# The first image of a fused two-layer kernel: projections in a new order, and preparation work on other engines

## What was changed

For image 0 alone, the projections of tiles 0 and 1 alternate: chunk 0 of both, chunk 1 of both, and so on; then tile 2. `place` gives a projection's position, by which the bank and the engine of the grid copy are chosen, so that tile 0 is copied by ScalarE and tile 1 by VectorE. x is prepared two chunks ahead in the same loop: `first` normalises and splits chunks 0 and 1 only, and each projection of tile 1, chunk n, is followed by the work for chunk n + 2. GpSimd makes the padded kernels: it clears `ebuf` first, makes unit 0, and then alternates one `split_x` with four of a unit's 16 copies, for units 1 and 2; units 3 to 5 follow. ScalarE clears the three grids with an activation and makes `wqh`. VectorE takes 8 statistics ahead of `wql` and 8 behind it. SP loads x first, and constants and `wp` last; `wp` has a signal of its own, on which TensorE waits. SP's store of kernel unit 0 stands in `first`, those of the others between the loads of x and the stores of grids. For image 1, the statistics move to tile 2 of image 0, and mean, variance, root and normalises to places further back (`late`). The copy `id16`, which nothing reads, is gone. Images 1 to 7 keep their order.

```diff
+        def place(first, T, n):
+            return 2 * n + T if first and T < 2 else T * NCH + n
+        def order(first):
+            return sorted(((T, n) for T in range(3) for n in range(NCH)), key=lambda tn: place(first, *tn))
         def bank_of(kind, i, n=0):
-            return {"p": (i * NCH + n) % 3, ...
+            return {"p": i % 3, ...
...
             @block.sync
                 def first(sp):
-                    for dst, src in ((K.id32[:], K.ident), (K.mask8[:], K.mask), (K.headsel[:], K.hsel), (K.bias[:], K.b1)):
-                        sp.dma_start(dst, src).then_inc(const_in.sem, 16)
                     load_x(0, 0)
                     sp.dma_start(ws, K.wqkvT.rearrange("k p o -> p k o")).then_inc(w_in.sem, 16)
-                    sp.dma_start(wp[:], K.wpT[0:2].rearrange("s p o -> p s o")).then_inc(w_in.sem, 16)
-                    for n in range(1, NCH // 2):
-                        load_x(0, n)
+                    load_x(0, 1)
                     sp.dma_start(view(RF, dw_at, (25, 6), (1, 25)), K.dwf.rearrange("t p k -> p t k"))\
                         .then_inc(taps_in.sem, 16)
                     sp.dma_start(view(RF, pw_at, (D, 6), (1, D)), K.pwT.rearrange("t p o -> p t o"))\
                         .then_inc(taps_in.sem, 16)
+                    load_x(0, 2)
+                    load_x(0, 3)
+                    for dst, src in ((K.id32[:], K.ident), (K.mask8[:], K.mask), (K.headsel[:], K.hsel), (K.bias[:], K.b1)):
+                        sp.dma_start(dst, src).then_inc(const_in.sem, 16)
+                    sp.dma_start(wp[:], K.wpT[0:2].rearrange("s p o -> p s o")).then_inc(wp_in.sem, 16)
+                    store_kernels(0)
...
                 def body(sp, b, attends, more):
+                    if not attends:
+                        for n in range(NCH // 2):
+                            if more:
+                                load_x(b + 1, n)
+                            if n % 2:
+                                store_kernels(1 + n // 2)
+                        for T in range(2):
+                            store_grid(b, T, first=True)
+                            store_kernels(3 + T)
+                        store_kernels(5)
+                        store_grid(b, 2)
...
             @block.gpsimd
+                def pad_kernels(t, ax):
+                    if ax == 0:
+                        taps_of(t)
+                    if ax == 0 and t >= 2:
+                        pool.wait_ge(pad_stored[t % 2].sem, pad_stored[t % 2].at(0, BLK * (t // 2) - 1))
+                    for part, src in enumerate((w5h_at, w5l_at)):
+                        for half, col, n in ((0, ax, 4 - ax), (1, 0, ax + 1)):
+                            last = pool.tensor_scalar(
+                                view(RF16, ebuf_at[t % 2] + (ax * 2 + part) * EROW + half * EHALF + (3 * 4 + col) * D,
+                                     (4 * D, 5), (1, n * D)),
+                                view(RF16, src + half * (4 - ax) * D, (5 * D, 5), (1, n * D)), 1.0, None, ALU.mult)
+                    if ax == BLK - 1:
+                        last.then_inc(padded.sem, 1)
                 def first(pool):
+                    zero_ready.credit(pool)
+                    pool.memset(zero[:], 0.0).then_inc(zero_ready.sem, 1)
                     for s in signals:
...
-                    for g in G:
-                        pool.memset(g[:], 0.0).then_inc(zeroed.sem, 1)
+                    for at in ebuf_at:
+                        pool.memset(view(RF16, at, (1, BLK * 2 * EROW)), 0.0).then_inc(pad_zeroed.sem, 1)
                     for t in TV:
...
+                    for ax in range(BLK):
+                        pad_kernels(0, ax)
                     for n in range(NCH):
                         split_x(0, n, low=False)
-                    for at in ebuf_at:
-                        pool.memset(view(RF16, at, (1, BLK * 2 * EROW)), 0.0).then_inc(pad_zeroed.sem, 1)
+                        pad_kernels(1 + n // BLK, n % BLK)
+                    for t in range(3, 6):
+                        for ax in range(BLK):
+                            pad_kernels(t, ax)
...
             @block.scalar
+                def prepare_x(b, n):
+                    normalise(b, 2 * n)
+                    normalise(b, 2 * n + 1)
+                    x_high(b, n)
                 def first(act):
+                    act.wait_ge(zero_ready.sem, zero_ready.at(0, 0))
+                    for g in G[1:]:
+                        act.activation(g[:], view(zero, 0, (0, GRIDS)), ACT.Copy).then_inc(grids_zeroed.sem, 1)
+                    act.wait_ge(w_in.sem, w_in.at(0, 0))
+                    act.activation(wqh[:], ws, ACT.Copy, scale=SW).then_inc(w_high.sem, 1)
+                    act.activation(G[0][:], view(zero, 0, (0, GRIDS)), ACT.Copy).then_inc(grids_zeroed.sem, 1)
                     root(0)
-                    for n in range(NCH):
...
+                    for n in range(2):
+                        prepare_x(0, n)
                 def body(act, b, attends, more):
+                    late = 0 if attends else 2
+                    for i, (T, n) in enumerate(order(not attends)):
+                        write_grid(b, T, n, not attends)
+                        if not attends and T == 1 and n + 2 < NCH:
+                            prepare_x(b, n + 2)
...
-                        if more and g >= 3:
-                            normalise(b + 1, g - 3)
+                        if more and g >= 3 + late:
+                            normalise(b + 1, g - 3 - late)
...
             @block.vector
                 def first(dve):
-                    dve.wait_ge(const_in.sem, const_in.at(0, 3))
-                    nc.vector.tensor_copy(K.id16[:], K.id32[:]).then_inc(const_done.sem, 1)
-                    nc.vector.tensor_scalar(K.gavg[:], K.mask8[:], 1.0 / D, None, ALU.mult).then_inc(const_done.sem, 1)
-                    dve.wait_ge(w_in.sem, w_in.at(0, 1))
-                    nc.vector.tensor_scalar(wqh[:], ws, SW, None, ALU.mult).then_inc(w_high.sem, 1)
+                    links[:] = -1, 0
+                    for i in range(8):
+                        stats(0, i)
                     dve.wait_ge(w_high.sem, w_high.at(0, 0))
                     for kt in range(2):
                         nc.vector.scalar_tensor_tensor(wql[:, kt, :], ...
-                    for i in range(16):
+                    for i in range(8, 16):
                         stats(0, i)
                     aggregate()
+                    dve.wait_ge(const_in.sem, const_in.at(0, 3))
+                    nc.vector.tensor_scalar(K.gavg[:], K.mask8[:], 1.0 / D, None, ALU.mult).then_inc(const_done.sem, 1)
...
-                    for n in range(NCH):
+                    for n in range(2):
                         x_low(0, n, 0)
                         x_low(0, n, 1)
                 def body(dve, b, attends, more):
+                    late = 0 if attends else 2
+                    for i, (T, n) in enumerate(order(not attends)):
+                        write_grid(b, T, n, not attends)
+                        if not attends and T == 1 and n + 2 < NCH:
+                            x_low(b, n + 2, 0)
+                            x_low(b, n + 2, 1)
...
+                        if more and not attends and T == 2:
+                            stats(b + 1, 2 * n)
+                            stats(b + 1, 2 * n + 1)
-                        if not attends and i % 3 == 2 and 5 <= i < 23:
-                            pad_kernels(i // 3 - 1)
...
             @block.tensor
                 def body(pe, b, attends, more):
-                    for i in range(3 * NCH):
-                        project(b, i // NCH, i % NCH)
+                    for i, (T, n) in enumerate(order(not attends)):
+                        project(b, T, n, not attends)
```

More of the change, by code:

```diff
@@ L238, in load_x, with store_grid @@
                         .then_inc(x_in[n].sem, 16)
-                def store_grid(b, T):
-                    wait_grid(sp, b, T * NCH + NCH - 2)
-                    wait_grid(sp, b, T * NCH + NCH - 1)
+                def store_grid(b, T, first=False):
+                    if first:
+                        wait_grid(sp, b, place(first, T, NCH - 1))
+                    else:
+                        wait_grid(sp, b, T * NCH + NCH - 2)
+                        wait_grid(sp, b, T * NCH + NCH - 1)
                     if T >= 4:
@@ L302, in body @@
                 def body(sp, b, attends, more):
-                    for i in range(3 * NCH):
-                        if attends and i < ATTEND:
+                    if not attends:
[9 more added lines that the diff above has]
+                        store_grid(b, 2)
+                    for i in range(3 * NCH) if attends else ():
+                        if i < ATTEND:
                             attend(b - 1, i)
@@ L307, in body @@
                             load_x(b + 1, i // 2)
```

(40 more changed lines are left out.)

122 lines of the change are left out of this document (53 added, 69 removed).

## The computation

```
x = x + attention(group_norm(x))         # layer 0
x = x + quantised_conv3x3(group_norm(x)) # layer 1
attention(x):
  qkv = conv1x1(x, w_qkv)                         # 768 channels: 32 heads of q, k, v with 8 each
  agg = conv1x1(conv5x5_depthwise(qkv), w_pw)     # grouped by 8 channels
  for both qkv and agg, each head: q, k = relu(q), relu(k); v gets a column of ones
      kv = k^T v summed over the 4096 pixels;  out = (q kv)[:8] / (q kv)[8]
  return conv1x1(out, w_proj)
```

## Baseline

| what | us |
|---|---|
| median of 3 runs | 3127.64 |
| lowest and highest | 3119.98, 3133.79 |
| the profiled execution, its own time | 3125.26 |
| span of the profiled execution, first to last instruction | 3123.5 |
| TensorE busy in it | 2877.5 |
| VectorE | 2263.3 |
| ScalarE | 1460.1 |
| GpSimd | 1364.6 |

### Profiler output for the unedited kernel

One profiled execution on the slowest core, in us unless ns is written; L12 is line 12 of the kernel. 1 busy time (PEld: TensorE's weight loads), 2 busy tenths in 40 slices (PEclk: granted clock), 3 DMA queues, 4 the chain that ended last, 5 costly groups with the idle time before them and its releaser, 6 DMA issues. The chain is left out here.

```text
span 3123.5 us, 70746 instructions
## 1 busy us (share of the span) xinstructions
PE 2877.5 (92%) x28192; PEld 1902.7 (61%) x28192; DVE 2263.3 (72%) x3459; ACT 1460.1 (47%) x2161; POOL 1364.6 (44%) x786
## 2 busy tenths in 40 slices
PE   4799999999999997899999999999868999999999
PEld 1566565666565665677777777777744445554554
DVE  7565666566665654798998989898577778877773
ACT  2546363645555443665665656566334323332230
POOL 4041422313140402876776777777345434344340
PEclk9899999999999997999999999999979999999999
DMA  5755748475666545776767676777343433343331
GB/s 194 227 189 156 231 138 253 132 222 160 197 189 190 152 156 177 169 173 162 176 163 173 158 169 165 175 163 169 101 147 97 135 121 124 115 137 129 121 115 68
DMA packets 287994, 499.00 MB, mean 160 GB/s; under 512 B 16944, under 2 KB 192176, under 8 KB 275376
## 3 DMA queue, kind: packets, MB, share of 16 engines
q1 hardware_dynamic: 287664, 494.31, 56.6%
HBM read 268.67 MB, written 225.57 MB: 158 GB/s over the span
## 5 line engine op out<-in xcount | busy, mean ns | idle before, releaser
L1793 PE MATMUL bank<-o_XQ,o_w 128*128 128x512 f16 x2304 | 516.5, 383 | 4.0 <-POOL o_XQ L1421 4.0
L1030 POOL TENSOR_TENSOR c_Xq<-c_Pq,c_Xq 128x1088 f16<-128x1088 f32 x128 | 352.3, 2772 | 153.4 <-ACT c_Xq L1051 153.4
L1030 POOL TENSOR_TENSOR c_Xv<-c_Pv,c_Xv 128x1088 f16<-128x1088 f32 x128 | 346.9, 2740 | 127.4 <-ACT c_Xv L1051 127.4
L1793 PEld LDWEIGHTS bank<-o_XQ,o_w 128*128 128x128 f16 x2304 | 224.7, 98 | 273.0 <-issue 8.3
L118 PE MATMUL bank<-d_XH,d_wqh 128*128 128x512 f16 x768 | 295.9, 385 | 32.7 <-DVE d_G L550 14.3
L355 POOL TENSOR_TENSOR d_XH<-d_X,d_zero 128x512 f16<-128x512 f32 x64 | 81.0, 1265 | 531.5 <-PE bank L120 515.1
L348 POOL TENSOR_TENSOR d_qhl<-d_qf,d_qhl 128x512 f16<-128x512 f32 x128 | 145.5, 1157 | 360.4 <-ACT d_qhl L433 360.4
L118 PE MATMUL bank<-c_W5k,c_Xk 128*128 128x128 f16 (+1 forms) x2048 | 276.5, 207 | 25.6 <-DVE c_Xk L1104 20.1
L1104 DVE TENSOR_TENSOR c_Xk<-c_Pk,c_Xk 128x1088 f16<-128x1088 f32 x128 | 295.7, 2310 | 0.1
L119 PE MATMUL bank<-d_XH,d_wql 128*128 128x512 f16 x768 | 295.7, 385 | 0.0
L120 PE MATMUL bank<-d_XL,d_wqh 128*128 128x512 f16 x768 | 295.2, 384 | 0.0
(11 more groups left out here) (182 smaller groups left out, 8154.2 us busy)
## 6 DMA issues: line engine op xcount, KB each, us to landing
grids<-d_G SPq DMA_DIRECT2D x64, 1156.0 KB, 9.4
grids<-d_G SPq DMA_DIRECT2D x16, 2312.0 KB, 10.5
c_Pk<-grids SPq DMA_DIRECT2D x32, 1156.0 KB, 8.9
c_Pv<-grids SPq DMA_DIRECT2D x32, 1156.0 KB, 8.5
c_Pq<-grids SPq DMA_DIRECT2D x32, 1156.0 KB, 10.6
d_X<-xp SPq DMA_DIRECT2D x32, 1024.0 KB, 13.4
d_XR<-xp SPq DMA_DIRECT2D x64, 512.0 KB, 4.2
x1a<-d_XR SPq DMA_DIRECT2D x64, 512.0 KB, 5.9
```

Of the source, the lines that this page charges most:

```text
L1030: pool.tensor_tensor(rows_of_blocks(kind, odd, i, 1), grid_rows(kind, odd, i), rows_of_blocks(kind, odd, i, 0), ALU.subtract).then_inc(spl ...
L1793: ins = nc.tensor.matmul(ps(("c", i))[:], w1[:, tap * 2 + kt, mt * 128:(mt + 1) * 128], view(XQ[par], kt * PADW * PADW + (8 * n + tap // 3 ...
```

## Measured

The edit saved 0.84% of the run time.

The changed kernel takes 3104.18 us (median of 8 runs, 3087.89 to 3114.36), the one before 3129.31 us (8 runs). The ratio is 0.9916 with a 95% interval of 0.9899 to 0.9934: by this ratio 26 us, or 0.8%, faster. The forecast was 3092 us, within 3080 to 3109, a gain of 35.5 us. So direction and range held, and a quarter of the gain did not come.

The account below looks back on a forecast made before the run. TensorE was taken to be held by VectorE's grid copies, late behind DMA stores. `pair` 36 us earlier, less 0.5 for late normalises, gave 35.5: 3125.3 became 3089.8, with 2.4 to the median 3092 us, range 3080 to 3109.

## Looking back

### What to carry to other kernels

When work is moved to another engine, price it as it will run beside its new neighbours, and look at its largest piece between two things that others wait for, not at its average. A wait that a profile hides behind other work (a credit, a table load, a queue position on SP) appears when that work is moved away: list the waits of every instruction moved, and what is queued behind them. An edit can be worth nothing without another (here the order without the padding's move), so undoing one shows its price beside the rest and not its own; and look whether what stays of the change, here SP's order, suits the part that was put back.

### What had not been expected of the hardware

GpSimd's small operations slow down beside two-input VectorE operations by about as much, in us, as those of 512 elements (0.53 to 0.98 us and 0.71 to 1.03 for 200 elements, against 1.03 to 1.58). A second activation table was loaded although one had served before, when ScalarE's first function changed from square root to copy; it cost nothing, as it was loaded before the wait. Behind the first ReLU of tile 4, the same work took 2986 to 3020 us in twelve profiles on several chips, so a part worth 5 us is seen by its mark in the profile and not by the time of a run.
